# A quantizer's 64 periods written out, and two stages without a block that primes semaphores

### Which function is being tuned?

```python
x = x + _L0(_gn(x), codebooks)      # stage one
x = x + _L1(_gn(x), ...)            # stage two: 1x1 and 3x3 convolution, rfft2 products of 8x8 patches
x = x + _L2(_gn(x), ...)            # stage three: four directional scans
x = x + _L3(_gn(x), ...)            # stage four: deformable sampling, convolution

def stage(res, cb):                 # _L0: for each of 8 codebooks, over 16384 vectors of 32
    d = sum(res * res, axis=1, keepdims=True) - 2.0 * einsum('ne,ke->nk', res, cb) + sum(cb * cb, axis=1)
    idx = argmin(d, axis=1)
    q = cb[idx]
    return (res - q, q)
```

### What was edited?

The loop is replaced by 64 periods that are all written out with constant waits. The priming block is gone from stages one and two, and START is 0 there. The codebooks are squared by VectorE in place of ScalarE, and VectorE's first instructions change order: squares first, then the first codebook's difference. The first codebook's four loads are issued by ScalarE ahead of its larger loads, not by SyncE behind x. Two small instructions of the chain that forms csq and normalises the first quarter of x change places.

```diff
@@ -52,15 +52,6 @@
 LOWEST = -3.0e38
 
 
-def prime(nc, semaphores):
-
-    with nc.Block() as block:
-        @block.sync
-        def _(sp):
-            for s in semaphores:
-                sp.sem_inc(s, START)
-
-
 def block_l0(nc, ps, X, io, const, w1):
 
 
@@ -70,6 +61,7 @@
 
 
 
+    START = 0
     ident16, iota, eps = const["ident16"], const["iota"], const["eps"]
     minus_iota, one, block_ones = const["minus_iota"], const["one"], const["block_ones"]
     with ExitStack() as ctx:
@@ -164,21 +156,15 @@
                 return None
             return v, (i - n) % UNITS, par if i >= n else 1 - par
 
-        def periods(eng, period, drain):
-
-
-            for i in range(UNITS):
-                period(i, i, True, 0, None)
-            with eng.Fori(0, (NC - 2) // 2) as q:
-                for u in range(2):
-                    for i in range(UNITS):
-                        period(q * (2 * UNITS) + (UNITS * (1 + u) + i), i, True, 1 - u, q + 1)
-            for i in range(UNITS):
-                period(ALL - UNITS + i, i, True, 1, NC // 2)
+        def periods(period, drain):
+
+
+            for w in range(ALL):
+                stage, i = divmod(w, UNITS)
+                period(w, i, True, stage % 2, (stage + 1) // 2 if stage else None)
             for i in range(drain):
                 period(ALL + i, i, False, 0, None)
 
-        prime(nc, semaphores)
         block = ctx.enter_context(nc.Block())
 
         @block.sync
@@ -192,8 +178,6 @@
                 sp.dma_start(squares[C * a:C * a + C],
                              io["codes_t"][2 * a:2 * a + 2].rearrange("s c k -> c s k")).then_inc(s_codes, 16)
             load_x(0)
-            for g in range(G):
-                sp.dma_start(ct_slot[C * g:C * g + C, 0, :], io["codes_t"][0]).then_inc(s_ct0, 16)
             for j in range(1, J):
                 load_x(j)
             for g in range(G):
@@ -332,21 +316,21 @@
                         pe.matmul(ps[:, PICK, :], block_ones[:], product[:, vi % 2, :],
                                   start=True, stop=True).then_inc(s_side, 1)
 
-            periods(pe, period, DRAIN)
+            periods(period, DRAIN)
 
         @block.scalar
         def _(act):
             act.dma_start(csq_w[:], io["csq_w"]).then_inc(s_first, 16)
             for name in FIRST_CONSTS:
                 act.dma_start(const[name][:], io[name]).then_inc(s_first, 16)
+            for g in range(G):
+                act.dma_start(ct_slot[C * g:C * g + C, 0, :], io["codes_t"][0]).then_inc(s_ct0, 16)
             act.dma_start(pick_csq[:], io["stage_row"]).then_inc(s_row, 16)
             act.dma_start(cb[:].rearrange("p s h a c -> p (s h a c)"),
                           io["codes"].rearrange("p s k c -> p (s k c)")).then_inc(s_cb, 16)
             for name in CONSTS:
                 if name not in FIRST_CONSTS:
                     act.dma_start(const[name][:], io[name]).then_inc(s_in, 16)
-            act.wait_ge(s_codes, START + 16 * G)
-            nc.scalar.activation(squares[:], squares[:], ACT.Square).then_inc(s_square, 1)
             act.wait_ge(s_row, START + 16)
             nc.scalar.copy(row_slot[:, 0, :], pick_csq[:, 0, :]).then_inc(s_row, 1)
             nc.scalar.copy(stage_row[:], pick_csq[:]).then_inc(s_row, 1)
@@ -410,7 +394,7 @@
                         else:
                             distance(v, vi, k // 2)
 
-            periods(act, period, DRAIN)
+            periods(period, DRAIN)
 
         @block.gpsimd
         def _(pool):
@@ -488,17 +472,10 @@
                 if early:
                     near(early[0], early[1], 1)
 
-            periods(pool, period, 0)
+            periods(period, 0)
 
         @block.vector
         def _(dve):
-            dve.wait_ge(s_ct0, START + 16 * G)
-            nc.vector.tensor_tensor(ct_slot[:, 0, PAIRED:], ct_slot[:, 0, PAIRED:], ct_slot[:, 0, :PAIRED],
-                                    ALU.subtract).then_inc(s_diff0, 1)
-            dve.wait_ge(s_square, START + 1)
-            nc.vector.tensor_tensor(squares[:, :, PAIRED:], squares[:, :, PAIRED:], squares[:, :, :PAIRED],
-                                    ALU.subtract).then_inc(s_square, 1)
-
             def measure(n, j):
                 dve.wait_ge(s_x[j], START + 16 * G)
                 for h in range(2):
@@ -535,6 +512,14 @@
                     normalise(2 if k == 1 else 3)
 
             first, rest = range(1), range(1, J)
+            dve.wait_ge(s_codes, START + 16 * G)
+            nc.vector.tensor_tensor(squares[:], squares[:], squares[:], ALU.mult).then_inc(s_square, 1)
+            dve.wait_ge(s_square, START + 1)
+            nc.vector.tensor_tensor(squares[:, :, PAIRED:], squares[:, :, PAIRED:], squares[:, :, :PAIRED],
+                                    ALU.subtract).then_inc(s_square, 1)
+            dve.wait_ge(s_ct0, START + 16 * G)
+            nc.vector.tensor_tensor(ct_slot[:, 0, PAIRED:], ct_slot[:, 0, PAIRED:], ct_slot[:, 0, :PAIRED],
+                                    ALU.subtract).then_inc(s_diff0, 1)
             measure(0, 0)
             gather(0, first)
             dve.wait_ge(s_csqp, START + 1)
@@ -546,13 +531,13 @@
                                            in1=ps[:, 0, :], op0=ALU.mult, op1=ALU.add).then_inc(s_csq, 1)
             dve.wait_ge(s_csq, START + 2)
             nc.vector.tensor_copy(csq[:], csq_left[:]).then_inc(s_csq, 1)
-            invert(0, first)
-            normalise(0)
             dve.wait_ge(s_csq, START + 3)
             nc.vector.scalar_tensor_tensor(out=csq_left[:], in0=csq[:], scalar=const["part_mask"][:, 1:2],
                                            in1=csq_left[:], op0=ALU.mult, op1=ALU.add).then_inc(s_csq, 1)
+            invert(0, first)
             dve.wait_ge(s_csq, START + 4)
             nc.vector.tensor_copy(csq[:], csq_left[:]).then_inc(s_csq, 1)
+            normalise(0)
 
             def find(i, k):
 
@@ -640,7 +625,7 @@
                 if done:
                     leave(done[1])
 
-            periods(dve, drain, DRAIN)
+            periods(drain, DRAIN)
             dve.wait_ge(s_out, START + UNITS)
 
 
@@ -790,7 +775,8 @@
                     pe.wait_ge(s_xi[g], START + INSIDE_LOADS + (j + 1) * TAP_LOADS)
                 done = (j * G + g) * PAIRS + 2 * pair
                 for py in (2 * pair, 2 * pair + 1):
-                    pe.wait_ge(s_qkv, START + done - 1 + py % 2 if done else START)
+                    if done:
+                        pe.wait_ge(s_qkv, START + done - 1 + py % 2)
                     for n in range(2):
                         for u in range(2):
                             at = P * (2 * py + u)
```

### Where does the old version spend its time?

How to read it: one execution, slowest core, us unless ns; L and a number is a source line. 1 busy time by engine, 2 the same in 40 slices (tenths; PEclk the granted TensorE clock), 3 DMA queues, 4 the chain that set the end, 5 groups by cost and what they waited for, 6 DMA issues and landing times. The chain is left out here.

```text
span 1589.1 us, 36189 instructions
## 1 busy us (share of the span) xinstructions
PE 1362.0 (86%) x11812; PEld 579.0 (36%) x11812; DVE 1238.6 (78%) x5000; ACT 973.1 (61%) x1650; POOL 1045.7 (66%) x773
## 2 busy tenths in 40 slices
PE   3899999999999999999997599994888857686775
PEld 1333333333333333333332466661665621121111
DVE  4999999989999899999998455545222247887886
ACT  2488888878888788888884244432000015756655
POOL 4589999979999889999993033323000028998986
PEclk9999999999999999999999799996999978998878
DMA  7000000000000000000000554421000011102001
GB/s 179 9 1 9 4 2 12 2 11 5 2 9 4 11 5 2 10 4 2 2 1 2 124 115 91 92 62 54 2 2 1 2 46 45 45 1 46 14 14 27
DMA packets 24618, 42.60 MB, mean 27 GB/s; under 512 B 8576, under 2 KB 14208, under 8 KB 24416
## 3 DMA queue, kind: packets, MB, share of 16 engines
q1 hardware_dynamic: 22112, 37.90, 9.9%
q10 hardware_dynamic: 2304, 2.24, 0.5%
HBM read 9.20 MB, written 2.10 MB: 7 GB/s over the span
## 5 line engine op out<-in xcount | busy, mean ns | idle before, releaser
L451 POOL TENSOR_SCALAR l_onehot<-l_ib,c_iota 128x512 bf16<-128x512 f16 x250 | 391.3, 1566 | 58.4 <-ACT l_ib L398 58.4
L560 DVE FIND_INDEX8 l_idx<-l_top,l_scored 128x8 uint32<-128x256 f32 x1024 | 413.7, 421 | 0.0
L256 PE MATMUL ps<-l_ct_slot,l_res 32*128 32x512 f32 x2048 | 409.3, 610 | 0.0
L577 DVE CUSTOM_DVE_ANT_0 l_scored<-ps,l_gain 128x256 f32<-128x256 f32 x1024 | 377.7, 417 | 18.5 <-ACT l_gain L380 17.7
L380 ACT ACTIVATE l_gain<-ps 128x768 f32<-128x768 f32 (+1 forms) x384 | 284.1, 740 | 116.5 <-PE ps L256 115.6
L1716 POOL TENSOR_TENSOR l_isum<-l_term 128x512 f32<-128x512 f32 x160 | 204.5, 1307 | 40.0 <-DVE l_term L1820 22.5
L279 PE MATMUL ps<-l_onehot,l_cbp_slot 128*32 128x512 bf16 x3072 | 215.9, 389 | 4.0 <-ACT l_signed L404 1.7
L250 PE MATMUL ps<-l_csq,l_row_slot 32*128 32x512 bf16 x1024 | 154.8, 396 | 19.6 <-DVE l_top L577 12.6
L256 PEld LDWEIGHTS ps<-l_ct_slot,l_res 32*128 32x128 f32 x2048 | 155.3, 194 | 11.4 <-issue 0.9
L1446 PE MATMUL ps<-l_isum,w_l_w_dsc 64*64 64x512 f32 x640 | 105.3, 718 | 62.5 <-POOL l_isum L1716 61.5
L398 ACT CAST l_ib<-ps 128x512 f16<-128x512 f32 x256 | 149.4, 583 | 2.0 <-PE ps L270 2.0
(11 more groups left out here) (178 smaller groups left out, 1940.4 us busy)
## 6 DMA issues: line engine op xcount, KB each, us to landing
l_xi<-l_xt SPq DMA_DIRECT2D x128, 128.0 KB
l_xi<-l_xz SPq DMA_DIRECT2D x36, 144.2 KB, 3.1
X<-in_x SPq DMA_DIRECT2D x16, 128.0 KB, 7.0
l_xr<-l_xt SPq DMA_DIRECT2D x32, 64.0 KB
out<-X SPq DMA_DIRECT2D x16, 128.0 KB, 2.1
l_ct<-in_codes_t SPq DMA_DIRECT2D x4, 448.0 KB, 10.6
l_ct_slot<-l_ct SPq DMA_DIRECT2D x7, 256.0 KB, 2.3
l_cbp_slot<-l_cbp SPq DMA_DIRECT2D x8, 96.0 KB, 1.9
```

Source lines behind the costliest of these rows:

```text
L256: pe.matmul(ps[:, at + n - FIRST[k], :], res[rows, i, P * tt:P * (tt + 1)], ct_slot[rows, par, :], start=False, stop=True, skip_group_chec ...
L451: nc.gpsimd.tensor_scalar(onehot[:, i % 2, g, 0, :], ib16[:, i % 2, g, :], iota[:, 0:1], None, ALU.is_equal).then_inc(s_near, 1)
L560: nc.vector.max_index(idx8[:, i % 2, n, :], top[:, i % 2, n:n + 1].to_broadcast([P, 8]), scored[:, WIDE * (k % 3) + n - FIRST[k], :]).then ...
L577: nc.vector.tensor_tensor_reduce(out=scored[:, WIDE * (k % 3) + m, :], in0=ps[:, WIDE * (k % 2) + m, :PAIRED], in1=gain[:, WIDE * (k % 2) ...
```

### How fast was the old version?

| what | value |
| --- | --- |
| median of 3 executions | 1588.69 us (1586.28 to 1595.27) |
| the profiled execution's own time | 1591.24 us |
| its span | 1589.1 us, 36189 instructions |
| VectorE busy, whole span | 1238.6 us (78%) |
| TensorE busy, whole span | 1362.0 us (86%) |
| first to last index cast of the quantizer (ScalarE, L394, x64) | 52.2 to 850.9 us |
| last VectorE instruction of stage one starts | 876.11 us |
| SyncE issues the first codebook's four loads | 8.30 to 10.60 us |
| ScalarE starts to square, after its table load at 11.01 us | 12.30 us |

### Did it help?

Faster: a run takes 1.3% less time than it did.

The change made the kernel faster: 1568.44 us (median of 4, 1565.97 to 1570.08) against 1587.49 us (median of 4, 1584.95 to 1595.27). The ratio is 0.9871, with a 95% interval of 0.9833 to 0.9908. The profiled execution took 1568.02 us, its span is 1566.2 us.

The account below looks back on a forecast made before the run. VectorE was taken to set the quantizer's pace. Jumps back 9.6 us, earlier first scores 10 us and stage two's entry 1.8 us sum to 21.4 us off 1588.7, so 1567 us, range 1560 to 1577 us.

Parts of the forecast that it names:

- the three causes it named: Loop's two jumps back, 9.6 us; opening up to the first scores, 10 us; VectorE's wait entering stage two, 1.8 us.
- the start: Opening of stage one: loads about 2.3 us earlier, codebook ahead of x, first scores near 19.5 us, 10 us less.
- the loop: Quantizer: written out there is no jump back, so VectorE's idle of 5.35 and 4.27 us goes, 9.6 us.
- stage two's entry: Entry of stage two without priming: VectorE's cost falls from 2.4 us to stage three's 0.6 us, 1.8 us less.
- three limits that it named: In the opening, ScalarE's row copies, its root and the first quarter of x hold first scores to near 19.5 us.
- the one put at nothing: Quantizer loop: registers in its waits cost nothing visible, and the 16 periods themselves will not get shorter.
- Restart of the instruction streams: At the loop's two jumps back, instruction streams restart and leave VectorE idle for 5.35 and 4.27 us.
- The way to the other side: Written-out periods: each of 32 added periods makes VectorE wait 1 us for instructions, 32 us, giving 1599 us; slower: 0.04.

### Why was the prediction right, and where its terms were off?

The time of 1567 us was within 1.5 us of the measured 1568.44 us, and the three causes it named are the ones that the runs show. That it came so near is partly luck: the start was put 2.5 us too small and the loop 2.3 us too large, a loss of 2.1 us was not foreseen, and the forecast began from 1588.7 us where the kernel before measured 1587.5.

**The main cause is the start.** The prediction had the first scores come 10 us earlier. They came 12.5 us earlier, TensorE's at 17.46 us in place of 29.94 and VectorE's at 20.88 in place of 33.37. With only the first codebook's loads put back behind x and VectorE's difference on it ahead of that on the squares, VectorE's first score moved from 20.88 to 29.65 us. With the whole old order of the start back (the squares on ScalarE as well) it was at 29.76 us, and the time 1576.1 us, 7.7 us more. So the cost was VectorE's first instructions, held by a load that had been queued late; squaring on ScalarE was not. The priming block was the other part: with the blocks of both stages back alone the first score was 3.1 us later and the time 1571.4 us. By whole times, too, the start is the larger part: with the periods written out and nothing else the kernel before took 1580.7 us, and the other 12.3 us down to 1568.4 (11.6 by the ratios) are the start and the 1.8 us of stage two's entry.

The term was sized too small twice: all loads were put 2.3 us earlier where they came 3.1 us earlier, and first scores near 19.5 us where they came at 17.46 us. Of the three limits that it named, ScalarE's root held VectorE for only 0.22 us. What filled the time before the normalising at 16.78 us was TensorE's sums, for which VectorE waited 1.52 us, and VectorE's own chain on csq from 13.29 us.

**The loop.** The prediction took VectorE's 9.6 us of idle around the two jumps back as the whole gain. Written out alone, on the old kernel, the idles went and the time was 1580.7 us, a ratio of 0.9944. But the 48 periods gained 7.3 us and not 9.6. The term that was wrong is the one put at nothing: that registers in the loop's waits cost nothing and that the period keeps its length without them. It got longer. A looped period took 12.416 us and a written-out one takes 12.476 us, which is 2.9 us in 48. That VectorE was busy throughout in both did not show which of the two is shorter; the difference goes with TensorE's code, since with the loop on every engine but TensorE the period stayed at 12.476 us.

**What the jump costs.** "Restart of the instruction streams" was right, and not for TensorE alone. TensorE's jump back is recorded with 3.6 to 4.0 us. VectorE's next wait or register instruction comes about 3 us after its jump back, where it comes after 1.15 us when the branch is not taken, and ScalarE starts its next instruction on the scores 2.3 us later than after such a branch. With TensorE's code written out and the loop on the other three engines, the 48 periods still cost 6.0 us more. GpSimd was not clearly held up. The page "Runtime: NRT & Kernel Launch" of the Trainium skill, section "Instruction fetch mechanics", says that a taken branch to code outside the window of two blocks must fetch it by DMA before execution goes on, and the trace agrees, with those 3.6 to 4.0 us. Part of VectorE's idle time may be the clock: TensorE's fell to half speed after the stop, and the longest idle, 5.35 us, stands where it stayed there longest, 6.8 us and not 3.4. That was not tried alone.

**Stage two's entry.** 2.4 us of VectorE's wait became 0.6 us, the 1.8 us that were forecast.

**The way to the other side.** It was feared that written-out code would have to be fetched and make VectorE wait. In the steady part VectorE was idle 0.17 us in 499 us. Nor was there more to fetch. The pages' rows for the two instruction queues (packets, MB, share), of the kernel before:

```profile
q8 instruction: 99, 1.62, 0.4%
q14 instruction: 103, 0.84, 0.2%
```

and of the kernel after:

```profile
q8 instruction: 94, 1.54, 0.4%
q14 instruction: 77, 0.63, 0.1%
```

The first count falls to 94 only when TensorE's periods are written out, the second from 92 to 77 when those of the other engines are as well. By these counts the loop fetched its body anew on each pass, and 48 written-out periods bring no more bytes than 16 run three times, but somewhat fewer.

**What was not forecast** is a loss of 2.1 us: the first 8 periods took 111.2 us and not 110.0, and the end of stage one 28.9 and not 28.0. Both go with TensorE's clock. In the eight traces (those of the kernels before and after and of the six that put a part back or took one out), the more of the first 8 periods was at half speed (1.2 GHz), the longer they took, with one exchange between neighbours: 106.8 us with 32.8 us of it, 110.0 with 39.1 in the kernel before, 111.2 with 44.4 in the kernel after, 112.5 with 47.8 and with 50.7. The end of the stage took 26.7 us where none of it was at half speed, 27.9 to 28.0 us with 3.4 to 5.6 us, and 28.9 and 29.0 us with some 8 us. Whether an early start makes the clock rise late or whether executions merely differ is open: the kernel after with the loop put back on all engines also started early, at 21.11 us, and had full speed at 53.9 us, where the kernel after had it at 68.8.

### What carries over to other kernels?

Read what the engine with the first work waits for, and ask when that load was issued, not how long it takes: the codebook's small load behind the first quarter of x moved the first score by 8.8 us, and the sums of the squares that stood behind it did not need it. A hardware loop over a long body can cost more than it saves: this one, of 16 periods, held TensorE for 3.6 to 4.0 us at each jump back and fetched no less code, and its two jumps reached the end of the kernel. When parts are judged by whole times alone, look at the same stretch of two traces too: the loop cost 6.1 us in its 48 periods while the medians showed 2.0.

### What was not expected of the hardware?

- TensorE's jump back stands in the trace with 3572 to 3993 ns, that of the other engines with 45 to 68 ns. For VectorE and ScalarE the record is short and the gap comes after it: VectorE's next wait or register instruction came 2.9 to 3.1 us later, against 1.15 us where the branch was not taken. The page "Advanced Engine Details and Errata" of the Trainium skill, section "Control Flow Timing", gives about 108 ns for a compare-and-branch; the records here lie on either side of it, and for a jump back they decide.
- The looped period, whose waits compare with registers, was not dearer than the written-out one, whose waits compare with constants: it was 0.06 us shorter. Why TensorE's looped code gives the shorter period was not found.
- The length of the opening follows the time that TensorE's clock spends at half speed. Three tiles' scores took 1.92 us at half speed and 1.02 us at full speed, and the first 8 periods ranged from 106.8 us (32.8 us of them at half speed) to 112.5 us (47.8 and 50.7 us). Kernels with nearly the same code differ in it: full speed came 31.6 to 50.9 us after the first score.
- Adding 1 to a semaphore took SyncE 59 ns each, one after the other. Two small blocks of 49 and 27 such instructions delayed the first load by 3.1 us and stage two by 1.8 us.
